# Attention weights split inside the expert loop, their transfer issued first, and the last expert's gelus grouped

## The chip, the cores and the metric

The kernel runs on one core of one Trainium2 chip. The metric is the device time of one execution in microseconds (us); the figure for a kernel is the median over its runs.

## The reference

Two layers follow each other on an input of 2 images, 256 channels and 16x16 positions (512 tokens in all). The first is a mixture of 8 experts with the two best chosen per token; the second is an attention over channels with a top-9 mask. Each works on a group-normalised copy of its input and adds its result to it.

```python
x = x + moe(_gn(x))        # out += combine[:, e] * ((gelu(x @ w1[e].T) * (x @ w3[e].T)) @ w2[e].T), e = 0..7
x = x + attention(_gn(x))  # qkv = xt @ w_qkv.T; scores = q k^T over positions (256x256), top 9 and diagonal kept,
                           # softmax, @ v, then @ w_proj.T + b_proj
```

## The kernel before

Every product is computed from float32 values split in two parts: a high part (the value rounded to the matmul's type) and a low part (value minus high part). A product is three passes: high by high, low by high, high by low. The high parts are written by ScalarE (ACT), the low parts of weights by GpSimd (POOL), the low parts of activations by VectorE (DVE) and some by GpSimd.

**The expert loop.** Each expert has two halves f = 0, 1 of its hidden width (128 rows each). For a half, TensorE (PE) computes `a` (w1) and `b` (w3) over all 512 tokens (`ab`, 12 matmuls of 128x512), and then the output product of the same half of the expert before (`y`, 6 matmuls). ACT takes the gelu of `a` (`gelu_a`), DVE multiplies it by `b` (`multiply`) and by the gate (`apply_gate`), ACT writes the high part of the result (`h_high`) and DVE the low part (`h_low`).

**Weights.** SyncE (SP) loads one expert's weights (768 KB) into one of two buffers. ACT works one expert ahead: while it handles the gelus of expert e it also writes the high parts of expert e + 1 (`ab_hi` for w1 and w3, 128x512; `y_hi` for w2, 128x256). POOL (`expert_lo`: `ab_lo`, `y_lo`) writes the low parts as soon as each high part is there. PE's `ab` waits for `wab_hi` before its first pass and for `wab_lo` before its second (L608). Experts 0, 1 and the high parts of 2 are written out by hand; a hardware loop of two turns, each with two experts, handles experts 2 to 5 (`Fori`, L322, L470, L722, L1019); expert 6 and the last one, 7, follow by hand. The last expert is worked image by image (256 tokens).

**The attention weights** (`wl_raw`, 128 x 2048, 1 MB) are loaded at the end of SP's list (L261). They are split in four pieces of 512 columns: ACT writes `wl_hi` (`wl_high(k)`, L466) and POOL `wl_lo` (L330 to L335), both after the loop, among the work of experts 6 and 7. PE asks for them only before the attention's first product (L841, L842).

**Order.** Each engine runs its instructions in the order in which they are written; all waits between engines are semaphores written by hand. An instruction that waits holds up everything behind it on its engine.

Of the kernel before, what the change touches and what calls it, by code (L numbers as in the profile page):

```python
# [28 lines left out]
P = 128  # L29
B, C, N = 2, 256, 256  # L30
# [4 lines left out]
E, FT = 8, 2  # L35
# [11 lines left out]
PIECE = 512  # L47
# [12 lines left out]
def build_program(nc, x, w_moe, w_gate, w_attn, bias, const, out):  # L60
# [3 lines left out]
    with ExitStack() as ctx:  # L64
# [53 lines left out]
        w_raw = sb("w_raw", [P, 3, WE])  # L118
# [11 lines left out]
        wl_raw = sb("wl_raw", [P, WL])  # L130
        wl_hi = sb("wl_hi", [P, WL], F32R)
        wl_lo = sb("wl_lo", [P, WL], F32R)
# [40 lines left out]
        const_in, gate_in, bias_in, wl_in = sem("const_in"), sem("gate_in"), sem("bias_in"), sem("wl_in")  # L173
        w_first = sem("w_first")
        w_in = [sem(f"w_in{s}") for s in range(3)]
# [45 lines left out]
        LAST = E - 1  # L221

        def image(b):
            return slice(b * N, (b + 1) * N)
# [12 lines left out]
        @block.sync  # L237
        def _(sp):
            for q in range(B * CT):
                b, t = q // CT, q % CT  # L240
                sp.dma_start(x_sb[:, t, b, :], x_v[:, t, b, :]).then_inc(x_in[q], 16)  # L241
            sp.dma_start(const_sb[:], const).then_inc(const_in, 16)

            sp.dma_start(w_raw[:, 0, 0:WAB], w_moe[0:P, 0:WAB]).then_inc(w_first, 16)
            sp.dma_start(gate_sb[:], w_gate).then_inc(gate_in, 16)
            sp.dma_start(w_raw[:, 0, WAB:WE], w_moe[0:P, WAB:WE]).then_inc(w_in[0], 16)
            sp.dma_start(w_raw[:, 1, :], w_moe[P:2 * P, :]).then_inc(w_in[1], 16)
            sp.dma_start(bias_sb[:], bias).then_inc(bias_in, 16)

            def load(e, s):  # L250
                sp.wait_ge(wy_hi, FT * (e - 1))
                sp.wait_ge(wy_lo, FT * (e - 1))
                sp.dma_start(w_raw[:, s, :], w_moe[bass.ds(e * P, P), :]).then_inc(w_in[s], 16)

            load(2, 0)
            with sp.Fori(1, E // 2 - 1) as i:
                load(2 * i + 1, 1)
                load(2 * i + 2, 0)

            sp.dma_start(w_raw[:, 2, :], w_moe[LAST * P:E * P, :]).then_inc(w_in[2], 16)  # L260
            sp.dma_start(wl_raw[:], w_attn).then_inc(wl_in, 16)  # L261
            for b in range(B):
                sp.wait_ge(res_ready, CT * b + 1)
                sp.dma_start(out_v[:, 0, b, :], res[:, CT * b, :]).then_inc(stored[0], 16)
            sp.wait_ge(stored[0], 16 * B)

        @block.gpsimd
        def _(pool):
# [6 lines left out]
            def low(out_, whole, hi, s):  # L275
                nc.gpsimd.tensor_tensor(out_, whole, hi.bitcast(F32), ALU.subtract).then_inc(s, 1)  # L276
# [8 lines left out]
            def y_lo(e, s, f, raw=None):  # L285
                pool.wait_ge(wy_hi, FT * e + f + 1)
                cols = slice(f * WU + WAB, (f + 1) * WU)
                low(w_lo[:, s, cols], w_raw[:, raw or s, cols], w_hi[:, s, cols], wy_lo)

            def expert_lo(e, s):  # L290
                pool.wait_ge(w_in[s], loads_of(e, s))
                for f in range(FT):
                    ab_lo(e, s, f)
                    y_lo(e, s, f)
# [24 lines left out]
            ab_lo(1, 1, 1)  # L319
            for f in range(FT):  # L320
                y_lo(1, 1, f)
            with pool.Fori(1, E // 2 - 1) as i:  # L322
                for s in range(2):
                    expert_lo(2 * i + s, s)
            expert_lo(LAST - 1, 0)
            pool.wait_ge(w_in[2], 16)
            for f in range(FT):
                ab_lo(LAST, 1, f, raw=2)
            pool.wait_ge(wl_in, 16)
            for f in range(FT):  # L330

                for k in (2 * f, 2 * f + 1):
                    pool.wait_ge(wl_hi_ready, k + 1)
                    piece = slice(k * PIECE, (k + 1) * PIECE)
                    low(wl_lo[:, piece], wl_raw[:, piece], wl_hi[:, piece], wl_lo_ready)  # L335
                y_lo(LAST, 1, f, raw=2)
            for b in range(B):

# [47 lines left out]
        def _(act):  # L386
# [18 lines left out]
            def y_hi(e, s, f, reused=True, raw=None):  # L405

                u = FT * e + f
                if reused:
                    act.wait_ge(y_done, u - 3)
                cols = slice(f * WU + WAB, (f + 1) * WU)  # L410
                copy(w_hi[:, s, cols], w_raw[:, raw or s, cols]).then_inc(wy_hi, 1)

            def gelu_a(e, f, cols=WHOLE, later=0, reused=True):
                u = FT * e + f + later
                act.wait_ge(a_done, u + 1)
                if reused:
                    act.wait_ge(ungated_ready, u - 1)
                nc.scalar.activation(gelu[:, f, cols], a_ps[f][:, cols], ACT.Gelu).then_inc(gelu_ready, 1)  # L418

            def h_high(e, s, f, cols=WHOLE, later=0, reused=True):  # L420
                act.wait_ge(h_ready, FT * e + f + later + 1)
                if reused:
                    act.wait_ge(y_done, FT * e + f - 3)
                copy(h_hi[:, s, f, cols], h[:, f, cols]).then_inc(h_hi_ready, 1)
# [39 lines left out]
            y_hi(2, 0, 1)  # L464

            def wl_high(k):  # L466
                piece = slice(k * PIECE, (k + 1) * PIECE)
                copy(wl_hi[:, piece], wl_raw[:, piece]).then_inc(wl_hi_ready, 1)

            with act.Fori(1, E // 2 - 1) as i:  # L470
                for s in range(2):
                    e = 2 * i + s
                    for f in range(FT):
                        gelu_a(e, f)
                        if f == 0:
                            act.wait_ge(w_in[1 - s], loads_of(e + 1, 1 - s))
                        ab_hi(e + 1, 1 - s, f)
                        h_high(e, s, f)
                        y_hi(e + 1, 1 - s, f)
            act.wait_ge(w_in[2], 16)  # L480
            for f in range(FT):
                ab_hi(LAST, 1, f, raw=2)
            act.wait_ge(wl_in, 16)
            for f in range(FT):
                wl_high(2 * f)
                wl_high(2 * f + 1)
                gelu_a(LAST - 1, f)
                h_high(LAST - 1, 0, f)
                y_hi(LAST, 1, f, raw=2)
            for b in range(B):  # L490
                for f in range(FT):
                    gelu_a(LAST, f, image(b), FT * b)
                    h_high(LAST, 1, f, image(b), FT * b)

            def qk_high(b, n):
                act.wait_ge(qk_ps, NT * b + n + 1)
# [362 lines left out]
        def _(dve):  # L859
# [13 lines left out]
            def low(out_, whole, hi, s):  # L873
                tt_op(out_, whole, hi.bitcast(F32), ALU.subtract).then_inc(s, 1)  # L874
# [69 lines left out]
            def apply_gate(e, s, f, cols=WHOLE, later=0, reused=True):  # L944

                u = FT * e + f + later
                dve.wait_ge(ungated_ready, u + 1)
                if reused:
                    dve.wait_ge(h_hi_ready, u - 1)
                    dve.wait_ge(h_lo_ready, u - 1 - later)  # L950
                tt_op(h[:, f, cols], ungated[:, s, f, cols], gates[:, bass.ds(e * T + cols.start, cols.stop - cols.start)],  # L951
                      ALU.mult).then_inc(h_ready, 1)
# [74 lines left out]
            def add_acc(t):  # L1027
                dve.wait_ge(y_done, FT * (LAST - 1))
                tt_op(tokens(x_acc)[:, t, :], acc[t][:], tokens(x_sb)[:, t, :], ALU.add).then_inc(x_acc_ready, 1)

            def block_sum(b):

                dve.wait_ge(last_done, b + 1)
                for t in range(CT):
                    dve.wait_ge(x_acc_ready, t + 1)
                    tt_op(x1[:, t, b, :], acc_last[b][:, t * N:(t + 1) * N], x_acc[:, t, b, :], ALU.add).then_inc(x1_ready, 1)
                for t in range(CT):
                    q = CT * b + t
                    dve.wait_ge(x1_ready, q + 1)
                    nc.vector.bn_stats(stats[:, q, :], x1[:, t, b, :]).then_inc(stats_ready, 1)  # L1040
                for t in range(CT):
                    dve.wait_ge(stats_ready, B * CT + CT * b + t + 1)
                    channel_moments(CT * b + t)
# [75 lines left out]
            for f in range(FT):  # L1119
                multiply(LAST, 1, f, image(0))  # L1120
                apply_gate(LAST, 1, f, image(0))
                add_acc(f)
            h_low(LAST, 1, 1, image(0), ready=last_lo_ready[1])
            multiply(LAST, 1, 0, image(1), FT)
            apply_gate(LAST, 1, 0, image(1), FT)
            block_sum(0)
            multiply(LAST, 1, 1, image(1), FT)
            norm_dev(1)
# [76 lines left out]
```

## Time and profile before

| | us |
|---|---|
| median of 3 runs | 112.91 |
| lowest and highest run | 112.72, 114.16 |
| span of the profiled execution (first to last instruction) | 110.9 |
| PE busy | 102.5 (92%) |
| DVE busy | 79.7 (72%) |
| POOL busy | 55.2 (50%) |
| ACT busy | 54.4 (49%) |

The span is measured inside the program, from its first instruction to its last; a run's time also holds what lies around it, 2.0 us here (112.91 - 110.9). A busy share is a mean over stages that have different limits, so the rows below are read stage by stage: the expert loop (about 31 to 73 us), the last expert (73 to 86.5 us) and the attention (from 86.5 us).

### The profile page before, as it was taken

What the parts mean: (1) busy time and instruction counts of PE and PEld (TensorE: products, weight loads), DVE (VectorE), ACT (ScalarE), POOL (GpSimd) and SP (SyncE); (2) the same over time, 40 slices, a digit from 0 to 9 for tenths busy, and PEclk for the clock granted to TensorE, in tenths of its full rate; (3) what the DMA queues carried; (4) which work ended last, traced back from release to release, by engine and by line L of the source; (5) the groups of instructions that cost most, each with busy time, mean ns of one, the idle gap of its engine ahead of it and who ended that gap; (6) DMA issues with size and microseconds to landing.
All of it is one profiled execution on the core that took longest, in us unless ns stands there. A gap on an engine that the chain in (4) does not pass through costs nothing.

```text
span 110.9 us, 1753 instructions
## 1 busy us (share of the span) xinstructions
PE 102.5 (92%) x523; PEld 80.4 (72%) x524; DVE 79.7 (72%) x187; ACT 54.4 (49%) x117; POOL 55.2 (50%) x65
## 2 busy tenths in 40 slices
PE   5975997799999999999999999999989999999990
PEld 2234784657578888888888888899789779797780
DVE  0667568989737776686695782567998948999962
ACT  4037631238354266246337529464341847896620
POOL 2047979101514663584375467999722021539410
PEclk9999999999999999999999999999999999999999
DMA  3894053450000350440697000000000000000022
GB/s 90 248 312 164 0 157 126 89 204 0 0 0 0 80 204 3 102 182 0 206 422 318 0 6 0 0 0 0 3 0 0 0 6 3 0 0 0 0 95 95
DMA packets 3031, 8.64 MB, mean 78 GB/s; under 512 B 592, under 2 KB 1744, under 8 KB 2896
## 3 DMA queue, kind: packets, MB, share of 16 engines
q1 hardware_dynamic: 2736, 8.29, 21.8%
q10 hardware_dynamic: 288, 0.26, 0.7%
q8 instruction: 3, 0.05, 0.2%
q14 instruction: 4, 0.03, 0.1%
HBM read 8.03 MB, written 0.52 MB: 77 GB/s over the span
## 4 chain that ended last, share of the span: by engine, by line
PE 29%; DVE 27%; ACT 16%; issue 11%; POOL 7%; DMA 3%; SPq 2%; DVEq 1%; ACTq 1%; POOLq 0%
DVE h L951 15%; DVE ungated L942 7%; PE bank L685 6%; PE bank L609 6%; ACT w_hi L387 6%; PE bank L775 5%; ACT gelu L418 5%; POOL w_lo L276 4%; DMA w_raw<-w_moe 3%; PE bank L793 2%; PE bank L671 2%; ACT h_hi L387 2%; ACT wl_hi L387 2%; PE bank L816 2%; SPq L241 2%
## 5 line engine op out<-in xcount | busy, mean ns | idle before, releaser
L276 POOL TENSOR_TENSOR w_lo<-w_raw,w_hi 128x256 fp32r<-128x256 f32 (+1 forms) x33 | 34.9, 1067 | 32.8 <-ACT w_hi L387 32.2
L387 ACT ACTIVATE h_hi<-h 128x512 fp32r<-128x512 f32 (+1 forms) x18 | 10.5, 585 | 28.0 <-DVE h L951 28.0
L951 DVE TENSOR_TENSOR h<-ungated,gates 128x512 f32<-128x512 f32 (+1 forms) x18 | 19.6, 1096 | 1.5 <-DVE ungated L942 1.2
L609 PE MATMUL bank<-xn_hi,w_hi 128*128 128x512 f32 (+1 forms) x68 | 20.1, 376 | 0.0
L609 PE MATMUL bank<-xn_lo,w_hi 128*128 128x512 f32 (+1 forms) x68 | 19.6, 370 | 0.0
L609 PE MATMUL bank<-xn_hi,w_lo 128*128 128x512 f32 (+1 forms) x68 | 19.5, 368 | 0.0
L874 DVE TENSOR_TENSOR h_lo<-h,h_hi 128x512 fp32r<-128x512 f32 (+1 forms) x16 | 11.2, 697 | 10.6 <-ACT h_hi L387 10.5
L387 ACT ACTIVATE w_hi<-w_raw 128x512 fp32r<-128x512 f32 (+1 forms) x32 | 15.8, 512 | 0.3 <-DMA w_raw<-w_moe 0.3
L942 DVE TENSOR_TENSOR ungated<-gelu,bank 128x512 f32<-128x512 f32 (+1 forms) x18 | 11.3, 628 | 6.5 <-ACT gelu L418 5.9
L609 PEld LDWEIGHTS bank<-xn_hi,w_hi 128*128 128x128 f32 x68 | 12.0, 188 | 3.1 <-issue 1.1
L609 PEld LDWEIGHTS bank<-xn_hi,w_lo 128*128 128x128 f32 x68 | 12.2, 188 | 2.4
L609 PEld LDWEIGHTS bank<-xn_lo,w_hi 128*128 128x128 f32 x68 | 12.1, 188 | 2.3
L418 ACT ACTIVATE gelu<-bank 128x512 f32<-128x512 f32 (+1 forms) x18 | 9.6, 535 | 7.3 <-PE bank L609 6.0
L685 PE MATMUL bank<-h_hi,w_hi 128*128 128x512 f32 (+1 forms) x40 | 11.2, 360 | 0.4 <-ACT h_hi L387 0.4
L685 PE MATMUL bank<-h_lo,w_hi 128*128 128x512 f32 (+1 forms) x40 | 10.8, 352 | 0.1
L685 PE MATMUL bank<-h_hi,w_lo 128*128 128x512 f32 (+1 forms) x40 | 10.7, 348 | 0.0
L685 PEld LDWEIGHTS bank<-h_hi,w_hi 128*128 128x128 f32 x40 | 6.9, 189 | 2.0 <-issue 0.9
L685 PEld LDWEIGHTS bank<-h_lo,w_hi 128*128 128x128 f32 x40 | 7.0, 188 | 1.3 <-POOL h_lo L276 0.3
L685 PEld LDWEIGHTS bank<-h_hi,w_lo 128*128 128x128 f32 x40 | 7.0, 189 | 1.1
L577 PE MATMUL bank<-still 128*128 128x512 bf16 x17 | 6.4, 527 | 1.3 <-DVE still L914 1.2
L276 POOL TENSOR_TENSOR wl_lo<-wl_raw,wl_hi 128x512 fp32r<-128x512 f32 x4 | 6.9, 1756 | 0.0
L273 POOL TENSOR_TENSOR rstd<-variance,const_sb 128x2 f32<-128x2 f32 x4 | 3.0, 748 | 6.8 <-DVE variance L893 6.8
(129 smaller groups left out, 151.7 us busy)
## 6 DMA issues: line engine op xcount, KB each, us to landing
w_raw<-w_moe SPq DMA_DIRECT2D x7, 768.0 KB, 4.4
wl_raw<-w_attn SPq DMA_DIRECT2D x1, 1024.0 KB, 8.1
x_sb<-x SPq DMA_DIRECT2D x4, 128.0 KB, 2.2
w_raw<-w_moe SPq DMA_DIRECT2D x1, 512.0 KB, 4.3
w_raw<-w_moe SPq DMA_DIRECT2D x1, 256.0 KB, 3.2
out<-expo SPq DMA_DIRECT2D x2, 128.0 KB, 1.7
out<-expo ACTq DMA_DIRECT2D x2, 128.0 KB, 1.7
const_sb<-const SPq DMA_DIRECT2D x1, 151.0 KB, 2.9
```

What stands on the lines that cost most here:

```text
L241: sp.dma_start(x_sb[:, t, b, :], x_v[:, t, b, :]).then_inc(x_in[q], 16)
L273: nc.gpsimd.tensor_tensor(rstd[:, cols], variance[:, cols], minus_half, ALU.pow).then_inc(rstd_ready, 1)
L276: nc.gpsimd.tensor_tensor(out_, whole, hi.bitcast(F32), ALU.subtract).then_inc(s, 1)
L387: copy = lambda out_, in_, **k: nc.scalar.activation(out_, in_, ACT.Copy, **k)
L418: nc.scalar.activation(gelu[:, f, cols], a_ps[f][:, cols], ACT.Gelu).then_inc(gelu_ready, 1)
L577: mm(into[:], still[:, 0:P], still[:], start=True, stop=True)
L609: last = mm(ps[:, cols], w, xx, start=(k == 0 and t == 0), stop=(k == 2 and t == CT - 1))
L685: done = mm(into(t), w[:, s, c:c + P], hh[:, s, f, cols], start=(t in first and k == 0), stop=(last and k == 2), skip_group_check=True)
L775: last = mm(qk_bank[b][n][:], xx[:, t, b, n * P:(n + 1) * P], w[:, c:c + 2 * C], start=(k == 0 and t == 0), stop=(k == 2 and t == CT - 1))
L874: tt_op(out_, whole, hi.bitcast(F32), ALU.subtract).then_inc(s, 1)
L942: tt_op(ungated[:, s, f, cols], gelu[:, f, cols], b_ps[f][:, cols], ALU.mult).then_inc(ungated_ready, 1)
L951: tt_op(h[:, f, cols], ungated[:, s, f, cols], gates[:, bass.ds(e * T + cols.start, cols.stop - cols.start)], ALU.mult).then_inc(h_ready, 1)
```

## The change

Four edits:

- SP issues the load of the attention weights and that of the last expert (into its own third buffer) before the loads of the loop, right after expert 1.
- ACT writes one piece of `wl_hi` at the end of each of the four experts of the hardware loop (after `y_hi` of its second half) instead of two pieces ahead of each gelu of expert 6. Both engines wait for the transfer once, before the loop.
- POOL writes the matching piece of `wl_lo` at the end of each of the four experts of its loop, behind a wait for ACT's piece, instead of during the last expert.
- Last expert, first image: both gelus stand ahead of both high halves, and the second high half of the last expert's w1 and w3 stands behind expert 6's first half. On DVE the two accumulator additions (`add_acc`) stand later.

```diff
@@ sync
             sp.dma_start(w_raw[:, 1, :], w_moe[P:2 * P, :]).then_inc(w_in[1], 16)
+            sp.dma_start(wl_raw[:], w_attn).then_inc(wl_in, 16)
+            sp.dma_start(w_raw[:, 2, :], w_moe[LAST * P:E * P, :]).then_inc(w_in[2], 16)
             sp.dma_start(bias_sb[:], bias).then_inc(bias_in, 16)
...
-            sp.dma_start(w_raw[:, 2, :], w_moe[LAST * P:E * P, :]).then_inc(w_in[2], 16)
-            sp.dma_start(wl_raw[:], w_attn).then_inc(wl_in, 16)
@@ gpsimd
+            pool.wait_ge(wl_in, 16)
             with pool.Fori(1, E // 2 - 1) as i:
                 for s in range(2):
                     expert_lo(2 * i + s, s)
+                    k = 2 * i + s - 2
+                    pool.wait_ge(wl_hi_ready, k + 1)
+                    piece = bass.ds(k * PIECE, PIECE)
+                    low(wl_lo[:, piece], wl_raw[:, piece], wl_hi[:, piece], wl_lo_ready)
             expert_lo(LAST - 1, 0)
             pool.wait_ge(w_in[2], 16)
             for f in range(FT):
                 ab_lo(LAST, 1, f, raw=2)
-            pool.wait_ge(wl_in, 16)
-            for f in range(FT):
-
-                for k in (2 * f, 2 * f + 1):
-                    pool.wait_ge(wl_hi_ready, k + 1)
-                    piece = slice(k * PIECE, (k + 1) * PIECE)
-                    low(wl_lo[:, piece], wl_raw[:, piece], wl_hi[:, piece], wl_lo_ready)
                 y_lo(LAST, 1, f, raw=2)
@@ scalar
+            act.wait_ge(wl_in, 16)
             with act.Fori(1, E // 2 - 1) as i:
...
                         y_hi(e + 1, 1 - s, f)
+                    wl_high(2 * i + s - 2)
             act.wait_ge(w_in[2], 16)
             for f in range(FT):
                 ab_hi(LAST, 1, f, raw=2)
-            act.wait_ge(wl_in, 16)
-            for f in range(FT):
-                wl_high(2 * f)
-                wl_high(2 * f + 1)
                 gelu_a(LAST - 1, f)
                 h_high(LAST - 1, 0, f)
                 y_hi(LAST, 1, f, raw=2)
-            for b in range(B):
-                for f in range(FT):
-                    gelu_a(LAST, f, image(b), FT * b)
-                    h_high(LAST, 1, f, image(b), FT * b)
+            for f in range(FT):
+                gelu_a(LAST, f, image(0))
+            for f in range(FT):
+                h_high(LAST, 1, f, image(0))
+            gelu_a(LAST, 0, image(1), FT)
+            h_high(LAST, 1, 0, image(1), FT)
+            gelu_a(LAST, 1, image(1), FT)
+            h_high(LAST, 1, 1, image(1), FT)
@@ vector
                 apply_gate(LAST, 1, f, image(0))
-                add_acc(f)
+            add_acc(0)
             h_low(LAST, 1, 1, image(0), ready=last_lo_ready[1])
             multiply(LAST, 1, 0, image(1), FT)
             apply_gate(LAST, 1, 0, image(1), FT)
+            add_acc(1)
             block_sum(0)
```

POOL's row in the hardware loop, first the kernel before: the low parts of the loop's first expert (two halves, each 128x512 and 128x256), then those of its second.

```order
L281 ISA [waits w_in0]
L276 TENSOR_TENSOR w_lo<-w_raw,w_hi 128x512 [waits wab_hi]
L276 TENSOR_TENSOR w_lo<-w_raw,w_hi 128x256 [waits wy_hi]
L281 REGISTER_ALU
L276 TENSOR_TENSOR w_lo<-w_raw,w_hi 128x512 [waits wab_hi]
L276 TENSOR_TENSOR w_lo<-w_raw,w_hi 128x256 [waits wy_hi]
L281 ISA [waits w_in1]
L276 TENSOR_TENSOR w_lo<-w_raw,w_hi 128x512 [waits wab_hi]
```

The same place in the changed kernel:

```order
L281 ISA [waits w_in0]
L276 TENSOR_TENSOR w_lo<-w_raw,w_hi 128x512 [waits wab_hi]
L276 TENSOR_TENSOR w_lo<-w_raw,w_hi 128x256 [waits wy_hi]
L281 REGISTER_ALU
L276 TENSOR_TENSOR w_lo<-w_raw,w_hi 128x512 [waits wab_hi]
L276 TENSOR_TENSOR w_lo<-w_raw,w_hi 128x256 [waits wy_hi]
L327 REGISTER_ALU
L276 ISA [waits wl_hi_ready]
L276 TENSOR_TENSOR wl_lo<-wl_raw,wl_hi 128x512
L281 ISA [waits w_in1]
L276 TENSOR_TENSOR w_lo<-w_raw,w_hi 128x512 [waits wab_hi]
```

A wait for `wl_hi_ready` and the piece of `wl_lo` now stand between the low parts of one expert and those of the next.

ACT's row in the changed kernel, second half of the loop's first expert and the start of its second (in the kernel before, the same rows without the ISA and the `wl_hi` row):

```order
L416 ACTIVATE gelu<-bank 128x512 [waits ungated_ready,a_done]
L399 REGISTER_ALU
L385 ACTIVATE w_hi<-w_raw 128x512 [waits b_done]
L421 REGISTER_ALU [waits h_ready]
L385 ACTIVATE h_hi<-h 128x512 [waits y_done]
L385 ACTIVATE w_hi<-w_raw 128x256 [waits y_done]
L385 ISA
L385 ACTIVATE wl_hi<-wl_raw 128x512
L413 REGISTER_ALU
L415 REGISTER_ALU [waits a_done]
L416 ACTIVATE gelu<-bank 128x512 [waits ungated_ready]
```

The piece of `wl_hi` that POOL waits for stands behind all that ACT does for the expert: both gelus, both high halves of h, and all high parts of the next expert's weights.

## Rows read from the trace of the kernel before

**Rows 1.** The page's slices: PE's busy tenths and its granted clock.
```profile
PE   5975997799999999999999999999989999999990
...
PEclk9999999999999999999999999999999999999999
```

**Rows 2.** Timeline of PE in the loop: start us, us, engine, line, operation, count.
```profile
40.21 0.63 PE L609 MATMUL bank<-xn_hi,w_lo 128*128 128x512 f32 x2
...
46.26 0.63 PE L609 MATMUL bank<-xn_lo,w_hi 128*128 128x512 f32 x2
...
65.33 0.63 PE L609 MATMUL bank<-xn_hi,w_lo 128*128 128x512 f32 x2
```

**Rows 3.** Timeline of POOL and one group of its instructions (durations ns min/median/max).
```profile
36.74 1.29 POOL L276 TENSOR_TENSOR w_lo<-w_raw,w_hi 128x512 fp32r<-128x512 f32 x1
...
39.71 0.94 POOL L276 TENSOR_TENSOR w_lo<-w_raw,w_hi 128x256 fp32r<-128x256 f32 x1 [1.68 <-ACT w_hi L387]
...
L276 POOL TENSOR_TENSOR wl_lo<-wl_raw,wl_hi x4: 1741/1758/1767, 70.7 to 76.5; 128x512 fp32r<-128x512 f32 x4
```

**Rows 4.** Timeline of ACT in the loop and the group of the wl_hi copies.
```profile
39.23 0.40 ACT L387 ACTIVATE w_hi<-w_raw 128x256 fp32r<-128x256 f32 x1
...
42.66 0.63 ACT L387 ACTIVATE h_hi<-h 128x512 fp32r<-128x512 f32 x1 [2.03 <-DVE h L951]
43.20 0.40 ACT L387 ACTIVATE w_hi<-w_raw 128x256 fp32r<-128x256 f32 x1
43.51 0.58 ACT L418 ACTIVATE gelu<-bank 128x512 f32<-128x512 f32 x1
...
L387 ACT ACTIVATE wl_hi<-wl_raw x4: 613/616/617, 68.1 to 72.7; 128x512 fp32r<-128x512 f32 x4
```

**Rows 5.** Timeline of DVE: gate products in the loop, and one beside wl_lo.
```profile
37.27 1.30 DVE L951 TENSOR_TENSOR h<-ungated,gates 128x512 f32<-128x512 f32 x1 [0.31 <-DVE ungated L942]
...
40.24 0.69 DVE L942 TENSOR_TENSOR ungated<-gelu,bank 128x512 f32<-128x512 f32 x1 [0.19 <-ACT gelu L418]
40.96 1.59 DVE L951 TENSOR_TENSOR h<-ungated,gates 128x512 f32<-128x512 f32 x1
...
70.52 0.76 DVE L951 TENSOR_TENSOR h<-ungated,gates 128x512 f32<-128x512 f32 x1
```

**Rows 6.** Timeline of the last expert: PE's output products, ACT's second high half.
```profile
76.10 0.40 PE L685 MATMUL bank<-h_hi,w_hi 128*128 128x256 f32 x2
...
77.55 0.48 PE L609 MATMUL bank<-xn_hi,w_hi 128*128 128x256 f32 x2
...
79.15 0.47 PE L685 MATMUL bank<-h_hi,w_hi 128*128 128x256 f32 x2
...
80.23 0.42 ACT L387 ACTIVATE h_hi<-h 128x256 fp32r<-128x256 f32 x1 [0.94 <-DVE h L951]
...
80.79 0.47 PE L685 MATMUL bank<-h_hi,w_hi 128*128 128x256 f32 x2 [0.37 <-ACT h_hi L387]
...
81.57 0.40 PE L609 MATMUL bank<-xn_hi,w_hi 128*128 128x256 f32 x2
```

**Rows 7.** Timeline: a DVE product that waited for PE, and the matmuls before it.
```profile
21.91 0.63 PE L609 MATMUL bank<-xn_lo,w_hi 128*128 128x512 f32 x2
...
22.64 0.69 DVE L942 TENSOR_TENSOR ungated<-gelu,bank 128x512 f32<-128x512 f32 x1 [0.55 <-PE bank L609]
```

**Rows 8.** Early loads: busy time and DMA by stretch; SP's loop loads; ACT's expert 2.
```profile
5.00:9.60 4.60, 3.00 (x15) 1.30 (x14) 2.53 (x11) 1.80 (x6) 2.52 (x4) 1.00 0.93 318
...
14.14 38.85 SPq L253 DMA_DIRECT2D w_raw<-w_moe  x5
...
26.66 0.63 ACT L387 ACTIVATE w_hi<-w_raw 128x512 fp32r<-128x512 f32 x1
```

**Rows 9.** Timeline of PE's start: warm-up matmuls and the first idle time.
```profile
1.19 4.45 PE L577 MATMUL bank<-still 128*128 128x512 bf16 x10 [1.19 <-DVE still L914]
...
6.71 1.02 PE L577 MATMUL bank<-still 128*128 128x512 bf16 x4
9.24 0.72 PE L637 MATMUL bank<-xn_hi,w_hi 128*128 128x256 f32 x4 [1.51 <-DVE xn_hi L905]
```

More of the change, by code:

```diff
@@ L466, in wl_high @@
             def wl_high(k):
-                piece = slice(k * PIECE, (k + 1) * PIECE)
+                piece = bass.ds(k * PIECE, PIECE)
                 copy(wl_hi[:, piece], wl_raw[:, piece]).then_inc(wl_hi_ready, 1)
+            act.wait_ge(wl_in, 16)
             with act.Fori(1, E // 2 - 1) as i:
```

## The prediction

> **What bounds the kernel now.** I read the page's slices first, then the timelines of the engines in the loop, then the last expert. PE's slices are full from about 31 us on, with one weaker slice near 80 us, at a granted clock of full speed throughout [rows 1]. So the loop is bound by PE. The second pass of `ab` (the first that needs POOL's low part) starts at 40.21 us for expert 3 and at 65.33 us for expert 6: three experts in 25.12 us, 8.37 us each [rows 2], without a gap between.
>
> What stands behind PE is a chain through all the other engines. Nothing in it ends last today, because it runs ahead: POOL's low part for expert 3 was written at 36.74 + 1.29 = 38.03 us, and PE asked for it at 40.21 us [rows 2, 3]. The margin there is 2.2 us. POOL could be that early because ACT writes an expert's high parts while the expert before is still being worked, and POOL follows each at once: `y_hi` ended at 39.63 us and POOL began at 39.71 us, 0.08 us later [rows 3, 4].
>
> **The change, part 1: POOL's new wait.** POOL finishes expert 2's low parts at about 36.7 us, and its next instruction now is the wait for piece 0 of `wl_hi`. ACT writes this piece at the very end of expert 2, in the place where the next gelu began at 43.51 us [rows 4]. Queued behind the wait on POOL are all low parts of expert 3, and PE waits for those at 40.21 us. ACT needs nothing of expert 3 for its piece, so this is a delay and no deadlock. It comes back at every expert of the loop, since each ends with such a wait.
>
> *The first stall.* With POOL idle, DVE's gate products get shorter: today those at 37.27 and 40.96 us took 1.30 and 1.59 us beside POOL's work, and the one at 70.52 us, which began before POOL's, took 0.76 [rows 5]. The first of the slow ones began within POOL's row of 1.29 us and ended 0.54 us after it [rows 3, 5]. I take 0.76 for both, so ACT arrives 0.54 + 0.83 = 1.37 us earlier. The piece starts at 43.51 - 1.37 = 42.14 and takes 0.62 (group of four, [rows 4]): 42.76. POOL: 0.08 later, 1.29 for the piece, 1.29 for `ab_lo`, 45.42. A matmul that waited for another engine began 0.14 us after it (80.23 + 0.42 to 80.79 [rows 6]): 45.56. PE asked at 40.21: **5.35 us lost**.
>
> For the piece of `wl_lo` the trace has two prices: 1.76 as it ran [rows 3], beside DVE's product, and 1.29 for a subtraction of the same shape that did not wait [rows 3]. In the new place DVE's `h_low` falls about 0.6 us ahead of POOL's start, so I take 1.29 and keep 1.76 for the range.
>
> *The next three stalls.* Let PE resume `ab` of an expert at time 0. From there to the end of the same expert's last `b` pass is 46.26 + 0.63 - 40.21 = 6.68 us [rows 2]. Then, each from a row:
>
> - DVE sees it after 0.10 us [rows 7]; `multiply` to `apply_gate` 0.72, `apply_gate` 0.76 [rows 5]: 8.26
> - ACT's `h_hi` follows the product's end (42.55) after 0.11; `y_hi` starts 0.54 after `h_hi`, and what comes next 0.31 after that [rows 4, 5]: `wl_hi` starts at 9.22, ends at 9.84
> - POOL 0.08 later, `wl_lo` 1.29, `ab_lo` of the next expert 1.29 [rows 3]: 12.50; PE 0.14: **12.64 us**
>
> The gelu lies within the 6.68 us: `a` is done one pass of three pairs before `b`. PE's own work in this turn is 8.37 us, so it idles 12.64 - 8.37 = 4.27 us, for experts 4, 5 and 6: **12.81 us**. After the last piece POOL has no such wait, and expert 7's low parts follow at once. The loop costs 5.35 + 12.81 = **18.16 us**.
>
> Bounds for one turn. Above: `apply_gate` begun 0.31 us after `multiply`'s end, as at 37.27, and not 0.03, as at 40.96 (+0.28), at 1.30 us (+0.54 [rows 5]), and the piece at 1.76 (+0.47): stall 5.56. Below: all four hand-overs (0.10, 0.11, 0.08, 0.14) at nothing: 3.84. First stall: 5.1 without its two hand-overs and 7.2 with both products as slow as now and the slow piece. Loop: 16.6 to 23.9 us.
>
> **Part 2: ACT's and POOL's added work.** Four `wl_hi` of 0.62 us and four `wl_lo` are the same work as before, moved. In the loop they are already counted above, as they stand on the new path.
>
> **Part 3: the last expert.** Today PE's six pairs for the first image's output take 81.57 - 79.15 = 2.42 us, while six such pairs take 77.55 - 76.10 = 1.45 us when nothing is missing [rows 6]. The 0.97 us are waits for POOL's low part and for ACT's `h_hi` at 80.23, which was late because the four `wl_hi` copies and the paired order held up ACT. In the changed kernel ACT enters expert 6 with nothing of this queued; counted from PE's second pass of expert 6, the `b` that the second `h_hi` needs ends at 10.9 us (76.10 - 65.33, and some 0.2 for the last pair), the steps from there to the end of `h_hi` take at most those of a product twice as wide (0.10 + 0.72 + 0.76 + 0.11 + 0.63 = 2.3 us), 13.2 us, and PE wants it at 13.82 + 0.73 = 14.55 us (79.15 - 65.33, and three pairs). So this wait goes: **-0.97 us**, between 0 and 0.97. The moved additions (`add_acc`) take DVE time ahead of `block_sum`, which must wait for those same pairs anyway; I cost them at nothing; without this cover one would cost about the 0.69 us of a DVE product of its size [rows 5].
>
> **Part 4: the transfers.** 1.0 and 0.77 MB more are queued early. The queue ran at 318 GB/s with 0.93 busy engines until 9.6 us [rows 8]; 1.8 MB more end about 5.6 us later, near 15.2. Expert 2's load, issued at 14.14, is then about 1 us later, and ACT uses it only at 26.66 [rows 8]: hidden. `wl_in` before the loop (35 us) costs nothing either. The loads of experts 4 to 6 wait for POOL's low parts and slip with them, but each still has more than a half expert until ACT wants it.
>
> **Part 5: PE's clock after a gap.** PE now idles 4 to 5 us four times. The only priced low rate here is at the start: ten warm-up matmuls took 4.45 us, 0.445 each (512 columns in that time is the 1.2 GHz level, though the record says full), and four later ones 1.02 us, 0.255 each [rows 9]. An idle time of 1.51 us left the rate as it was [rows 9]; nothing longer is in the trace. The sum takes the clock as held. The Trainium skill, TensorE: Matmul & The Clock Gate, section Why this matters for your kernels, warns of idle gaps between bursts of matmuls, after which the clock goes back to half; no row here shows one as long as the new ones, so this is a rival below.
>
> **Sum.** 18.16 - 0.97 = +17.2 us. The profiled execution spans 110.9 us, which becomes 128.1; the time around it, 2.0 us to the median of 112.9, stays: **130.1 us**, 15% slower.
>
> **Rivals.**
>
> - *The clock falls in the gaps.* For: gaps nearly three times as long as any in the trace. Against: the granted clock is full in every slice, also around the 1.51 us gap. A low stretch as at the start (4.45 us, in which ten matmuls are done that take 2.55 us later) loses 1.9 us, all on the path, since PE's 6.68 us open each turn. One fall gives 132.0, four give 137.7.
> - *Only the first stall counts.* If later pieces were ready when POOL asks, only 5.35 - 0.97 would remain: 117.3. Against: ACT's piece of each expert needs that expert's `b`, which PE makes after POOL's low part.
> - *Not slower: POOL's wait is hidden.* This needs the piece to be on ACT so early that POOL gets to expert 3's low part before 40.21, that is a delay under the 2.2 us margin. Then only the last expert's gain is left: 111.9. It decides at the place of one copy in ACT's row; that row puts it 7.4 us behind (45.42 against 38.03).
>
> **How the numbers follow.** The loop with a held clock has 0.58, the clock falling 0.30, only the first stall 0.07, the hidden wait 0.05. The likeliest one's own range is 128.5 (16.6 - 0.97) to 136.8 (23.9, no gain in the last expert). About 2% is what a measurement of this kernel can tell from no change. Slower by more than that: the first three cases, 0.95. Within: most of the last, 0.04; faster 0.01. The range of 127.5 to 136.5 holds the held clock but for its upper corner, in which all bounds meet, and one to three falls.
>
> **What would show it.** PE waiting for POOL's `w_lo` four times, some 5.3 us once and 4.3 us three times; POOL waiting for ACT's `wl_hi` ahead of each; turns of 12.6 us in place of 8.37; `apply_gate` near 0.76; no gap between the six pairs near the last expert's first image. A `wl_hi` that starts before the second `h_hi` of its expert, or a low part of expert 3 written before it, would make the prediction wrong; matmuls of 0.445 us after a gap would show the clock.

## The result, and the profile after

| | before | after |
|---|---|---|
| median in the comparison, 4 runs each (us) | 113.53 | 139.1 |
| lowest and highest run | 112.72, 114.35 | 138.58, 139.65 |
| span of the profiled execution | 110.9 | 136.8 |
| PE busy | 102.5 | 111.4 |
| POOL busy | 55.2 | 51.2 |

The ratio is 1.228 (95% interval 1.221 to 1.235): slower by 23%, where 15% was forecast. In some executions, as in the profiled ones of `e2_behind`, `e5_loop`, `e6_tail` and `e7_early` below, the clock is also low between 10.5 and 16 us, and the comparisons leave the slowest executions out; a median over all executions, where a text below gives one, can therefore lie above what the ratio says.

The page's slices of the changed kernel, which answer to [rows 1]:

```profile
PE   6848999999990599439952999079999999999980
...
PEclk9999779999999779977997579977999999999997
```

PE has four holes between slices 13 and 27, and behind each the granted clock is low. PE's busy time grew by 8.9 us with the same matmuls, so its work itself became slower: by 7.3 us behind the holes (the account below), and by most of the rest in slices 5 and 6, where the clock is low as well. There four pairs of matmuls take 3.43 us (15.41 to 18.84) instead of 1.94, but before the change PE idled for 1.31 us soon after them, so little of this reaches the loop.

The waits of the changed kernel (engine, line, what it waits for: us in total, times, longest):

```profile
POOL wl_lo L276 <- ACT wl_hi L385: 34.5, 4, 10.3
...
PE bank L609 <- POOL w_lo L276: 17.1, 4, 5.0
```

POOL waits four times for ACT's piece of `wl_hi`, and PE four times for POOL. The timeline of the first stall, ACT first, then POOL, then PE (start us, us, engine, line, operation, count, idle before and its releaser):

```profile
42.45 0.40 ACT L385 ACTIVATE w_hi<-w_raw 128x256 fp32r<-128x256 f32 x1
42.76 0.61 ACT L385 ACTIVATE wl_hi<-wl_raw  x1
...
43.59 1.26 POOL L276 TENSOR_TENSOR wl_lo<-wl_raw,wl_hi  x1 [6.14 <-ACT wl_hi L385]
44.81 3.87 POOL L276 TENSOR_TENSOR w_lo<-w_raw,w_hi 128x512 fp32r<-128x512 f32 x4
...
40.51 0.63 PE L609 MATMUL bank<-xn_hi,w_hi 128*128 128x512 f32 x2
46.12 1.11 PE L609 MATMUL bank<-xn_hi,w_lo 128*128 128x512 f32 x2 [4.99 <-POOL w_lo L276]
47.03 1.05 PE L609 MATMUL bank<-xn_lo,w_hi 128*128 128x512 f32 x2
47.88 1.05 PE L609 MATMUL bank<-xn_hi,w_hi 128*128 128x512 f32 x2
...
49.59 0.68 PE L609 MATMUL bank<-xn_lo,w_hi 128*128 128x512 f32 x2
50.10 0.62 PE L685 MATMUL bank<-h_hi,w_hi 128*128 128x512 f32 x2
...
60.28 1.22 PE L609 MATMUL bank<-xn_hi,w_lo 128*128 128x512 f32 x2 [3.98 <-POOL w_lo L276]
...
74.37 1.22 PE L609 MATMUL bank<-xn_hi,w_lo 128*128 128x512 f32 x2 [4.09 <-POOL w_lo L276]
...
89.74 0.73 PE L609 MATMUL bank<-xn_hi,w_lo 128*128 128x512 f32 x2 [4.01 <-POOL w_lo L276]
```

The chain is the one of the prediction: last high part of the expert, `wl_hi`, `wl_lo`, then the low part that PE asked for. Without the wait the second pass would have begun one pair behind 40.51, at 40.97; it began at 46.12. Then the rate: pairs of the same matmul follow each other after 0.85 us (47.03 to 47.88) where they take 0.47 in the kernel before (40.21 to 40.67) and, from 50.10 on, here too. The stretches say it in one view (columns: us, then busy us of PE, PEld, DVE, ACT, POOL with counts, granted clock, DMA share, GB/s):

```profile
40.50:46.10 5.60, 0.64 (x3) 0.19 (x1) 1.96 (x3) 1.74 (x4) 2.51 (x3) 1.00 0.10 40
46.10:50.10 4.00, 3.98 (x10) 3.13 (x11) 0.00 (x0) 1.12 (x2) 2.58 (x3) 0.57 0.00 2
50.10:60.20 10.10, 6.20 (x27) 4.69 (x25) 4.14 (x6) 3.48 (x7) 2.46 (x3) 0.99 0.23 78
60.20:64.00 3.80, 3.72 (x10) 2.99 (x11) 0.00 (x0) 1.11 (x2) 2.63 (x4) 0.59 0.00 0
...
74.30:80.50 6.20, 6.13 (x15) 4.81 (x16) 1.00 (x2) 1.12 (x2) 2.62 (x4) 0.51 0.00 0
...
89.70:94.20 4.50, 4.46 (x13) 3.51 (x14) 0.48 (x1) 0.60 (x1) 3.85 (x4) 0.62 0.02 4
```

The four stretches behind the gaps have a granted clock of 0.51 to 0.62: most of each at the lower level, 1.2 GHz, between stretches at the upper one (2.4 GHz). The Trainium skill, TensorE: Matmul & The Clock Gate, section Why this matters for your kernels, warns that idle gaps between bursts of matmuls put the clock back to half; the trace agrees, four times in four at gaps of 3.98 to 4.99 us.

**The account of the 25.9 us of span**, along PE's timeline:

- Loop's first product at 32.03 instead of 31.26 us: 0.77. At expert 0's first product, 9.86 against 9.24 [rows 9], 0.62 of it is there already.
- First stall: 46.12 - 40.97 = 5.15.
- Three turns of 14.16, 14.09 and 15.37 us (46.12, 60.28, 74.37, 89.74), 43.62 in all, against 25.12 before [rows 2]: 18.50. Experiment `e1_warm` parts this into 12.82 of waiting and 5.68 of clock.
- Low clock behind the last gap: six pairs from 89.74 to 94.19, 4.45 against 2.80 for the same six before (65.33 to 68.13): 1.65.
- Last expert: the delay falls from the 26.07 of the points above to 24.84 at the attention's first product (111.38 against 86.54): -1.23.
- Behind it 1.1 more, none of it in PE's work, which is 24.83 late at its last product too. The page gives the output's transfers 2.2 to 2.3 us to landing, 1.7 before. This was not followed up.

### The profile page after: what moved, and what is told of

It is laid out like the page before. It is cut to its first block, busy times and chain, and to the rows that moved or that the text cites. A ratio compares the mean times of both kernels' runs of the same rounds, so it can differ in the third digit from the quotient of the medians.

```text
span 136.8 us, 1762 instructions
## 1 busy us (share of the span) xinstructions
PE 111.4 (81%) x523; PEld 86.3 (63%) x524; DVE 72.6 (53%) x187; ACT 55.3 (40%) x117; POOL 51.2 (37%) x65
## 4 chain that ended last, share of the span: by engine, by line
PE 60%; DVE 10%; issue 8%; ACT 7%; POOL 7%; DMA 3%; SPq 2%; DVEq 1%; ACTq 1%; POOLq 0%
PE bank L609 32%; PE bank L685 12%; PE bank L775 4%; POOL w_lo L276 4%; DVE h L951 3%; DMA w_raw<-w_moe 3%; ACT w_hi L385 3%; DVE ungated L942 3%; PE bank L793 2%; PE bank L671 2%; ACT wl_hi L385 2%; DVE xn_lo L910 2%; PE bank L816 1%; PE bank L658 1%; SPq L241 1%
## 5 line engine op out<-in xcount | busy, mean ns | idle before, releaser
L276 POOL TENSOR_TENSOR w_lo<-w_raw,w_hi 128x256 fp32r<-128x256 f32 (+1 forms) x33 | 32.8, 1016 | 24.8 <-ACT w_hi L385 24.8
L609 PE MATMUL bank<-xn_hi,w_lo 128*128 128x512 f32 (+1 forms) x68 | 23.2, 427 | 17.1 <-POOL w_lo L276 17.1
L609 PEld LDWEIGHTS bank<-xn_hi,w_lo 128*128 128x128 f32 x68 | 14.1, 221 | 21.4 <-POOL w_lo L276 18.8
L385 ACT ACTIVATE h_hi<-h 128x512 fp32r<-128x512 f32 (+1 forms) x18 | 10.5, 583 | 30.1 <-DVE h L951 30.1
L609 PE MATMUL bank<-xn_hi,w_hi 128*128 128x512 f32 (+1 forms) x68 | 22.5, 415 | 0.0
L609 PE MATMUL bank<-xn_lo,w_hi 128*128 128x512 f32 (+1 forms) x68 | 22.3, 413 | 0.0
L276 POOL TENSOR_TENSOR wl_lo<-wl_raw,wl_hi x4 | 5.0, 1261 | 34.5 <-ACT wl_hi L385 34.5
L874 DVE TENSOR_TENSOR h_lo<-h,h_hi 128x512 fp32r<-128x512 f32 (+1 forms) x16 | 10.5, 657 | 10.5 <-ACT h_hi L385 10.4
L609 PEld LDWEIGHTS bank<-xn_lo,w_hi 128*128 128x128 f32 x68 | 14.1, 216 | 3.0
L609 PEld LDWEIGHTS bank<-xn_hi,w_hi 128*128 128x128 f32 x68 | 13.4, 209 | 3.5 <-issue 1.1
L951 DVE TENSOR_TENSOR h<-ungated,gates 128x512 f32<-128x512 f32 (+1 forms) x18 | 12.7, 711 | 1.5 <-DVE ungated L942 1.2
```

What stands on the lines that cost most here:

```text
L385: copy = lambda out_, in_, **k: nc.scalar.activation(out_, in_, ACT.Copy, **k)
L609: last = mm(ps[:, cols], w, xx, start=(k == 0 and t == 0), stop=(k == 2 and t == CT - 1))
```

## The experiments

**Is the part over the forecast the clock?** `e1_warm` is the changed kernel with dummy matmuls on PE behind each expert of the loop, which fill most of each stall and leave the wait as it is.

```diff
+WARM_GAP = 16
...
+            def keep_warm():
+                for half in gates_ready:
+                    pe.wait_ge(half, E // 2)
+                warm(WARM_GAP, bank[5])
...
                 expert(2 * i, 0)
+                keep_warm()
                 expert(2 * i + 1, 1)
+                keep_warm()
```

> The changed kernel with 16 warm-up matmuls (128x512, into a bank that nothing uses in the loop) on PE behind each expert of the hardware loop, where PE otherwise idles 4 to 5 us. Theory (the gaps come from POOL's wait, and the clock falls because of the gaps): the four waits stay, the clock stays at 2.4 GHz, the low stretches of about 7.6 us in sum go, so 139.1 falls to about 131.5 and one turn from resume to resume is 12.6 us. Rival (the clock falls for another reason, such as the load on the whole chip): matmuls of 0.43 us stay behind each gap, 139 us or more. Rival (16 matmuls are more than the gap holds): the turns become longer than 12.6 us.

129.74 us (129.49 to 130.02), ratio 1.146 (1.139 to 1.154), 1.8 us less than expected. The page's clock:

```profile
PEclk9999999999999999999999999999999999999999
```

PE's timeline, the first fill and the four second passes of `ab`:

```profile
40.20 3.63 PE L578 MATMUL bank<-still 128*128 128x512 bf16 x16
...
45.82 0.73 PE L610 MATMUL bank<-xn_hi,w_lo 128*128 128x512 f32 x2 [1.53 <-POOL w_lo L277]
...
58.44 0.73 PE L610 MATMUL bank<-xn_hi,w_lo 128*128 128x512 f32 x2 [0.54 <-POOL w_lo L277]
...
71.14 0.73 PE L610 MATMUL bank<-xn_hi,w_lo 128*128 128x512 f32 x2 [0.62 <-POOL w_lo L277]
...
83.76 0.73 PE L610 MATMUL bank<-xn_hi,w_lo 128*128 128x512 f32 x2 [0.54 <-POOL w_lo L277]
```

The clock is full throughout, and the turns are 12.62, 12.70 and 12.62 us: the waiting is still there, 37.94 - 25.12 = 12.82 us, and the time is that of the forecast. PE does more work here than in the changed kernel and ends 9.4 us earlier. Low rate in the loop makes 5.68 + 1.65 = 7.3 of that. In the two profiled executions, 8.6 us of span apart, 0.3 more lie ahead of the first stall (46.12 against 45.82) and 1.1 behind PE's last product; the remaining 0.8 us is that the profiled executions lie off their medians.

**Half of the fill.** `e8_warm8` is the same with `WARM_GAP = 8`.

> The changed kernel with 8 warm-up matmuls in place of 16 behind each expert, so that 2 to 3 us of each gap are left empty. Theory (what counts is the empty time that is left, and a gap of 2.4 us was already followed by low-rate matmuls in the run with the piece in the middle): most gaps are still followed by matmuls of 0.43 us, 136 to 139 us. Rival (half the filling is enough): full rate throughout, about 130 us.

134.46 us (132.47 to 136.98): less than expected, and not the rival's 130. PE's timeline:

```profile
45.05 0.74 PE L610 MATMUL bank<-xn_hi,w_lo 128*128 128x512 f32 x2 [3.25 <-POOL w_lo L277]
...
73.48 1.09 PE L610 MATMUL bank<-xn_hi,w_lo 128*128 128x512 f32 x2 [2.33 <-POOL w_lo L277]
...
87.65 0.73 PE L610 MATMUL bank<-xn_hi,w_lo 128*128 128x512 f32 x2 [2.26 <-POOL w_lo L277]
```

The stretches behind the first and the last gap, columns as before:

```profile
45.00:50.00 5.00, 4.96 (x15) 3.94 (x16) 0.89 (x2) 1.12 (x2) 2.62 (x3) 0.66 0.25 50
...
87.60:92.00 4.40, 4.35 (x19) 3.57 (x20) 1.63 (x2) 0.60 (x1) 3.89 (x4) 1.00 0.00 0
```

Of four gaps of 3.25, 2.27, 2.33 and 2.26 us, three were followed by the low rate and the last was not. A fall that doesn't always come fits a time below the expected one, and the spread of 4.5 us between executions.

**Is it POOL's wait, and only its place?** `e2_behind` keeps every edit and lets POOL work one expert further ahead, so that the piece stands behind low parts that PE needs sooner. The new wait is still there.

```diff
+            expert_lo(2, 0)
             with pool.Fori(1, E // 2 - 1) as i:
                 for s in range(2):
-                    expert_lo(2 * i + s, s)
+                    expert_lo(2 * i + s + 1, 1 - s)
                     k = 2 * i + s - 2
                     pool.wait_ge(wl_hi_ready, k + 1)
...
-            expert_lo(LAST - 1, 0)
```

> The changed kernel with POOL one expert ahead: expert 2's low parts stand before the loop, and in the loop POOL writes the next expert's low parts first and the piece of wl_lo after them, so the wait for wl_hi has nothing urgent behind it. The same work on every engine. Theory (the place of the wait is the cause): no idle PE in the loop, full clock, and only the last expert's gain of about 1.2 us is left: 111.5 to 112.5 beside about 113 before. Rival (the added work on ACT, POOL and DVE in the loop is what costs): PE still waits for low parts or for gelus in each expert, 116 us or more.

The median over seven executions is 113.05 us: three took 111.17 to 111.62 and four 113.05 to 113.52. The ratio to before is 0.985 (0.977 to 0.993). PE's loop as one stretch, columns as before:

```profile
32.00:74.00 42.00, 42.00 (x181) 33.43 (x180) 27.58 (x30) 21.78 (x45) 28.66 (x24) 1.00 0.17 57
```

POOL's timeline, one expert of the loop:

```profile
45.58 0.94 POOL L276 TENSOR_TENSOR w_lo<-w_raw,w_hi 128x256 fp32r<-128x256 f32 x1 [1.68 <-ACT w_hi L385]
46.48 1.30 POOL L276 TENSOR_TENSOR wl_lo<-wl_raw,wl_hi  x1
```

PE is busy for 42.00 of 42.00 us at full clock, and `wl_lo` waits for nothing. The stalls and the low rate in the loop are gone with this one move, so the whole loss hangs on the place of one wait in POOL's order.

**The other side of the same wait.** `e3_first` leaves POOL as changed and moves ACT's piece from the end of each expert to its start. `e4_middle` puts it behind the first half's `y_hi`.

```diff
@@ e3_first, inside act.Fori
+                    wl_high(2 * i + s - 2)
...
-                    wl_high(2 * i + s - 2)
@@ e4_middle
                         y_hi(e + 1, 1 - s, f)
-                    wl_high(2 * i + s - 2)
+                        if f == 0:
+                            wl_high(2 * i + s - 2)
```

> The changed kernel with ACT's piece of wl_hi at the start of each expert instead of its end; POOL's wait stands where the change put it. Theory (the wait is long only because the piece stands behind everything else on ACT): POOL waits little, the low part of expert 3 comes about 1.3 us later than before the change and still inside the margin of 2.2 us, no gap on PE: 111.5 to 113. Rival (a wait between two experts on POOL always delays the low parts past PE): a gap of 1 us or more at each expert, 117 us or more.

> The changed kernel with ACT's piece of wl_hi behind the first half of each expert instead of the second. Theory, by the same sum: first piece ready near 39.5 us, expert 3's low part near 42.1, PE loses about 2.0 us once; after that a turn of 8.3 us fits PE's own 8.37, so no further gap, and a gap of 2 us leaves the clock at 2.4 GHz: about 114 us. Rival (each expert pays again): four gaps of about 2 us, 120 us or more. If the clock falls in a gap of 2 us, 1.5 to 2 us more for it.

`e3_first`: 112.58 us over 10 executions, ratio 0.990 (0.985 to 0.995), no gap in the loop. `e4_middle`: 116.78 (116.04 to 118.34), ratio 1.029 (1.020 to 1.038), above the expectation. Its PE timeline:

```profile
42.80 0.73 PE L610 MATMUL bank<-xn_hi,w_lo 128*128 128x512 f32 x2 [2.39 <-POOL w_lo L276]
...
43.95 1.05 PE L610 MATMUL bank<-xn_hi,w_hi 128*128 128x512 f32 x2
...
52.88 0.73 PE L610 MATMUL bank<-xn_hi,w_lo 128*128 128x512 f32 x2
...
61.76 0.73 PE L610 MATMUL bank<-xn_hi,w_lo 128*128 128x512 f32 x2 [0.26 <-POOL w_lo L276]
```

The start of an expert on ACT is early enough and its middle is not: one gap of 2.39 us, after which pairs fall to the low rate (0.62 granted over the next 4.5 us, six pairs in 4.45 instead of 2.80), and then turns of 10.08, 8.88 and 8.79 us (the last to 70.55), of which the first holds that loss. The expectation was 114 us, or 115.5 to 116 with a fall of the clock. The fall came, at 1.65 us, against the theory that a gap of 2 us leaves the clock; and two losses of 0.4 to 0.5 us more came where none was expected, as POOL's low part is late again (0.26 and 0.16 us of waiting) in a turn that was to fit PE's own 8.37.

**The parts alone.** `e5_loop` is `e2_behind` with the last expert as before; `e6_tail` is the kernel before with only the last expert's new order of gelus, high halves and additions (the last expert's second high half of w1 and w3, which the change also moved, stays where it was; in `e5_loop` it stays moved); `e7_early` is the kernel before with only SP's early loads.

```diff
@@ e6_tail, onto the kernel before (e5_loop takes this out of e2_behind)
-            for b in range(B):
-                for f in range(FT):
-                    gelu_a(LAST, f, image(b), FT * b)
-                    h_high(LAST, 1, f, image(b), FT * b)
+            for f in range(FT):
+                gelu_a(LAST, f, image(0))
+            for f in range(FT):
+                h_high(LAST, 1, f, image(0))
...
-                add_acc(f)
+            add_acc(0)
...
+            add_acc(1)
@@ e7_early, onto the kernel before
+            sp.dma_start(wl_raw[:], w_attn).then_inc(wl_in, 16)
+            sp.dma_start(w_raw[:, 2, :], w_moe[LAST * P:E * P, :]).then_inc(w_in[2], 16)
             sp.dma_start(bias_sb[:], bias).then_inc(bias_in, 16)
```

> The split of the attention weights inside the loop without the stalls (POOL's piece behind the next expert's low parts, early transfers), but the last expert in the order of the kernel before: gelu and high half in pairs, additions where they were. Theory (the last expert's gap came from the four wl_hi copies ahead of expert 6's gelus): the gap between the six output pairs goes without any new order there, so about 1.0 us of the gain stands, 112 us. Rival (the new order of the last expert makes the gain): 113 us, as before, with a gap of about 1 us left near the last expert's first image.

> The kernel before with only the last expert's new order (both gelus of the first image ahead of both high halves, additions later); the attention weights are loaded and split where they were. Theory (the copies are the cause of the gap): the gap shrinks little, 112.5 to 113. Rival (the order is the cause): the gap goes, about 112 us.

> The kernel before with only SP's loads in the changed order: the attention weights' and the last expert's transfers right behind expert 1's. Theory (hidden): 113 us, as before, expert 2's weights about 1 us later and not waited for. Rival (1.8 MB more in the queue delay the first loads, since PE's loop began 0.8 us later in the changed kernel's profile): 113.5 to 114 us with the loop's start later by 0.5 us or more.

`e5_loop`: 111.96 us, ratio 0.988 (0.981 to 0.995). `e6_tail`: 112.95, ratio 0.996 (0.991 to 1.001), not told from no change. `e7_early`: 113.18, ratio 0.999 (0.994 to 1.004), nothing. What separates the first two is read on the output pairs of [rows 6]. First `e5_loop`, then `e6_tail`, from the first pair to the sixth:

```profile
80.19 0.40 PE L681 MATMUL bank<-h_hi,w_hi 128*128 128x256 f32 x2
...
81.60 0.40 PE L681 MATMUL bank<-h_lo,w_hi 128*128 128x256 f32 x2
```

```profile
80.49 0.48 PE L689 MATMUL bank<-h_hi,w_hi 128*128 128x256 f32 x2
...
81.42 0.50 PE L689 MATMUL bank<-h_lo,w_hi 128*128 128x256 f32 x2 [0.22 <-POOL h_lo L276]
...
82.23 0.40 PE L689 MATMUL bank<-h_lo,w_hi 128*128 128x256 f32 x2
```

First to sixth start takes 1.20 us where nothing is missing (104.97 to 106.17 in the changed kernel) and 81.33 - 79.15 = 2.18 before. Without the copies it is 1.41, with the new order alone 1.74: of the gap of 0.98 us the copies on ACT and POOL (with the moved high half) explain 0.77, the paired order 0.44, and the two overlap.

**A version that beats both, and its control.** `e9_behind_warm` is `e2_behind` with ten dummy matmuls in place of four ahead of the first products (`WARM_LATE = 10`); `e10_before_warm` is the kernel before with that line alone.

> The version with POOL's piece behind the next expert's low parts, plus 6 more warm-up matmuls (10 in place of 4) in the idle time of 1.5 to 2.4 us before PE's first products, where its profile showed matmuls of 0.43 us from 11.45 us on. Theory (idle time makes the low rate there too): the low rate near the start goes, about 111.2 us in nearly all executions. Rival (the low rate at the start comes from the small matmuls behind it, not from that gap): as the version without them, 111.2 to 113.5.

> The kernel before with the same 6 more warm-up matmuls and nothing else. Theory (idle time makes the low rate at the start): 112.6 us, the upper executions near 114 us go, about 0.5% below the kernel before. Rival (no part in it): 113 to 113.4 us, as before.

`e9_behind_warm`: 111.44 us (111.13 to 112.31), ratio 0.988 (0.983 to 0.993): 1.2% faster than the kernel before. By the ratio it is not told from `e2_behind` (0.985), but none of its six executions lies above 112.31, where four of the seven of `e2_behind`, on another chip, took 113 us or more. `e10_before_warm`: 112.88 (112.68 to 113.53), ratio 0.9985 (0.9956 to 1.0013). It is not told from no change, but the upper executions of the kernel before go (highest 113.53, against 114.65 without). So the gain of `e9_behind_warm` comes from the change's own edits, not from the warm-up.

## Why the prediction missed, step by step

**The step that failed** is the sentence of part 5, "The sum takes the clock as held". It put the low rate at nothing; the runs show 7.3 us for it. Each of the four gaps was followed by 3.1 to 6.1 us of low rate (the stretches above, by their granted clock). Against the turns of `e1_warm` the falls cost 1.54, 1.39 and 2.75 us, and the last 1.65: 1.8 on the mean, against the 1.9 that the rival took from the warm-up [rows 9]. The rival was thus right in mechanism and, on the mean, in price (single falls cost 1.4 to 2.8), and its 137.7 us is 1.4 from the time measured. What failed was its weight: 0.30 against 0.58, and a range that ended at three falls, though the four gaps were alike. The row that spoke against it was a gap of 1.51 us at full clock [rows 9]. The gaps of `e1_warm` (0.54 to 1.53 us, none followed by a low rate) agree with it, but it says nothing of a gap three times as long. Nor was it safe for its own size: `e6_tail` has the same place and the same 1.51 us, and the low rate sets in about a microsecond later:

```profile
9.55 0.71 PE L641 MATMUL bank<-xn_hi,w_hi 128*128 128x256 f32 x4 [1.51 <-DVE xn_hi L909]
10.52 1.11 PE L641 MATMUL bank<-xn_hi,w_hi 128*128 128x256 f32 x4 [0.27 <-DVE xn_hi L909]
11.43 1.91 PE L651 MATMUL bank<-xn_hi,w_lo 128*128 128x512 f32 x4
```

In the kernel before the last two of these groups take 0.74 and 1.09 us. A row from one execution could not show that a gap leaves the clock as it is.

**Part 1, POOL's wait: as forecast.** The first stall was 5.15 us (5.35 forecast), each later turn 12.62 to 12.70 (12.64) with the clock held. That the turn agrees to 0.1 us is in part luck: in the second turn of `e1_warm` two hand-overs are longer than forecast (0.19 us from PE to DVE instead of 0.10, 0.22 from ACT to POOL instead of 0.08), and POOL's two low parts with the hand-over to PE take 2.55 us instead of 2.72. The pieces of `wl_lo` took 1.26 us and not 1.76. The gate product lost its company and went to 0.69 us (0.76 forecast, 1.30 and 1.59 in [rows 5]). From the timelines of DVE and POOL in the changed kernel:

```profile
41.11 0.69 DVE L951 TENSOR_TENSOR h<-ungated,gates 128x512 f32<-128x512 f32 x1
...
57.74 1.26 POOL L276 TENSOR_TENSOR wl_lo<-wl_raw,wl_hi  x1 [9.07 <-ACT wl_hi L385]
```

The Trainium skill, SBUF — State Buffer, section Who interferes with whom, has a DVE instruction with two inputs in SBUF contend with a GpSimd instruction that reads it. The rows agree: the gate product, with two such inputs, changes with POOL's idleness, and `multiply`, which reads one input from a PSUM bank, takes 0.69 us in both kernels.

**Part 2, moved work at nothing:** held. With the wait off the path (`e2_behind`, `e3_first`) ACT and POOL carry all of it in the loop, and PE has no gap.

**Part 3, the last expert:** -0.97 forecast, as the most that the stage could give. The six pairs run without a gap, and the delay falls by 1.23 us over the stage, so some 0.2 us outside the six pairs went too. The cause was given as copies and order together; the parts alone show the copies as the larger. `add_acc` showed no cost.

**Part 4, transfers hidden:** `e7_early` shows it, at a ratio of 0.999.

**The rest:** 0.77 us ahead of the loop and 1.1 at the output belong to no edit that an experiment could find. With the same loads expert 0's first product began anywhere from 8.98 us (`e8_warm8`) to 9.90 (`e2_behind`). The output's transfers land after 1.7 us in `e1_warm`, as before, while two of the four take 2.5 us in `e10_before_warm`, which has none of the change's edits.

## What to carry to other kernels

A wait put into an in-order engine's row delays all that is queued behind it, so a moved piece of work belongs where its input is already there: POOL one expert further ahead, or ACT's piece first, turns 23% slower into 1% faster with the other edits kept. Price a gap on TensorE as the gap and the low rate behind it, and do not let one short gap without a fall speak for a longer one, or for the next of its size. Dummy matmuls in a stall give back the clock (7.3 of the 9.4 us here), but not the stall.

## What was not expected of the hardware

- Gaps of 2.3 to 2.4 us were already followed by the low rate (`e4_middle` once, `e8_warm8` twice), and one of 2.26 us was not. In `e4_middle` the execution of 116.04 us has a mean granted clock of 1.000 (0.985 in the profiled one), so the fall does not come in each.
- Ahead of the first products, gaps of 1.34, 1.51, 1.99 and 2.38 us were followed by it within 2 us (`e5_loop`, `e6_tail`, `e7_early`, `e2_behind`), and gaps of 1.00, 1.21, 1.32, 1.51 and 1.51 us were not (`e3_first`, `e4_middle`, `e8_warm8`, `e1_warm`, before). Behind the changed kernel's 1.77 us it came only 5 us later. At these lengths the gap alone did not decide; what else does was not tried.
- The low stretches differed in length, 3.1 and 6.1 us behind gaps of nearly equal length (3.98 and 4.09 us).
- With ten dummy matmuls in place of four the first idle time fell from 1.51 us [rows 9] to 0.21, and the kernel's upper executions went with it. PE's timeline of `e10_before_warm`:

```profile
6.93 2.32 PE L577 MATMUL bank<-still 128*128 128x512 bf16 x10
9.46 0.71 PE L637 MATMUL bank<-xn_hi,w_hi 128*128 128x256 f32 x4 [0.21 <-DVE xn_hi L905]
```
